# A cross-attention kernel: a reordered first stage with filler products, and a tail shared by two engines

**Profile.** How to read it: one execution, slowest core, us unless ns; L and a number is a source line. 1 busy time by engine, 2 the same in 40 slices (tenths; PEclk the granted TensorE clock), 3 DMA queues, 4 the chain that set the end, 5 groups by cost and what they waited for, 6 DMA issues and landing times.

```text
span 122.6 us, 2340 instructions; the slowest of 8 cores (119.5 to 122.6 us)
## 1 busy us (share of the span) xinstructions
PE 105.4 (86%) x984; PEld 92.7 (76%) x984; DVE 59.2 (48%) x96; ACT 59.2 (48%) x111; POOL 15.0 (12%) x17
## 2 busy tenths in 40 slices
PE   5856763934999989999999999999999999999861
PEld 5745753933997977987997898799789879889660
DVE  0220223023026966956961992696299169628301
ACT  4323131031044964945927663592676458067710
POOL 2000002000024060050060031007002400000000
PEclk9995555555569999999999999999999999999998
DMA  2989994000000000000000000000000000000001
GB/s 48 261 254 325 354 332 179 0 0 0 5 0 0 0 0 5 0 0 0 8 3 0 0 5 0 0 0 5 0 0 0 5 0 0 5 0 0 0 5 43
DMA packets 2458, 5.65 MB, mean 46 GB/s; under 512 B 272, under 2 KB 784, under 8 KB 2320
## 3 DMA queue, kind: packets, MB, share of 16 engines
q1 hardware_dynamic: 2016, 4.98, 13.0%
q10 hardware_dynamic: 432, 0.53, 1.6%
HBM read 5.37 MB, written 0.13 MB: 45 GB/s over the span
## 4 chain that ended last, share of the span: by engine, by line
PE 75%; issue 16%; ACT 3%; DVE 2%; POOL 1%; POOLq 0%; DVEq 0%; ACTq 0%
PE ps L408 38%; PE ps L513 12%; PE ps L486 10%; PE ps L499 8%; PE ps L447 5%; PE ps L417 2%; ACT probs_T L283 2%; DVE c_hl L329 1%; DVE xnT L378 0%; ACT k_hl L266 0%; ACT v L283 0%; POOL rstd L233 0%; ACT c_hl L288 0%; DVE osb L399 0%; DVE xn L369 0%
## 5 line engine op out<-in xcount | busy, mean ns | idle before, releaser
L408 PE MATMUL ps<-c_hl,wk_hl 128*128 128x512 f32 (+1 forms) x108 | 27.0, 401 | 8.0 <-DVE c_hl L329 8.0
L408 PEld LDWEIGHTS ps<-c_hl,wk_hl 128*128 128x128 f32 x108 | 20.1, 210 | 14.4 <-issue 8.2
L408 PE MATMUL ps<-wv_hl,c_hl 128*128 128x256 f32 x192 | 29.4, 315 | 1.0 <-DVE wv_hl L329 1.0
L408 PEld LDWEIGHTS ps<-wv_hl,c_hl 128*128 128x128 f32 x192 | 28.5, 224 | 1.7 <-DVE wv_hl L329 1.2
L387 DVE TENSOR_REDUCE minus_max<-ps 128x1 f32<-128x1024 f32 x16 | 18.8, 1219 | 18.5 <-PE ps L486 18.5
L278 ACT ACTIVATE probs<-ps,minus_max 128x1024 f32<-128x1024 f32 x16 | 17.9, 1120 | 11.6 <-DVE minus_max L387 11.6
L283 ACT COPY probs_T<-ps 128x512 f32<-128x512 f32 x32 | 16.5, 599 | 4.1 <-PE ps L499 4.0
L513 PE MATMUL ps<-probs_T,v 128*64 128x128 f32 x256 | 16.1, 276 | 0.8 <-ACT probs_T L283 0.8
L513 PEld LDWEIGHTS ps<-probs_T,v 128*64 128x64 f32 x256 | 14.0, 137 | 2.1 <-ACT probs_T L283 0.8
L486 PE MATMUL ps<-k_hl,q_hl 64*128 64x512 f32 x96 | 13.3, 404 | 0.0
L329 DVE TENSOR_TENSOR k_hl<-ps,k_hl 128x512 fp32r<-128x512 f32 x16 | 10.3, 683 | 4.8 <-ACT k_hl L266 4.8
(11 more groups left out here) (35 smaller groups left out, 59.8 us busy)
## 6 DMA issues: line engine op xcount, KB each, us to landing
c_raw<-ctx SPq DMA_DIRECT2D x4, 256.0 KB, 5.8
wq_raw<-wq SPq DMA_DIRECT2D x2, 512.0 KB, 9.6
wo_raw<-wo SPq DMA_DIRECT2D x1, 1024.0 KB, 13.3
wv_raw<-wv SPq DMA_DIRECT2D x3, 256.0 KB, 10.1
wk_raw<-wk SPq DMA_DIRECT2D x2, 384.0 KB, 10.6
wv_raw<-wv ACTq DMA_DIRECT2D x1, 256.0 KB, 5.9
x_and_nw<-x ACTq DMA_DIRECT2D x1, 129.0 KB, 7.7
wk_raw<-wk ACTq DMA_DIRECT2D x1, 128.0 KB, 3.9
```

The lines of the kernel that those rows point to most:

```text
L408: last = mm(dst, lhs(l, c), rhs(r, c), start=(m == 0), stop=(m == len(terms) - 1))
```

**Starting point.**

| what | before |
|---|---|
| time, median of 3 runs (range) | 123.69 us (123.6 to 124.33) |
| the profiled execution's own time | 124.41 us |
| its span, slowest core (all cores) | 122.6 us (119.5 to 122.6) |
| TensorE matmul busy | 105.4 us (86%) |
| VectorE, ScalarE busy | 59.2 us (48%) each |
| mean granted TensorE clock of the cores | 0.884 (the slowest core) to 0.958 |

**Computes.**

```python
var = mean(square(x), axis=-1)
normed = x * rsqrt(var + 1e-6) * norm_w                 # x: 2 x 512 x 256
q, k, v = heads(normed @ wq), heads(c @ wk), heads(c @ wv)  # c: 2 x 1024 x 256
attn = softmax(q @ k.T)                                 # 16 heads of 64
out = x + merge(attn @ v) @ wo
```

**Patch.** All loads of the first stage go to SyncE's queue in a new order. The first key columns become four units of 256 columns, each with its own bank. The plan casts context pieces earlier relative to the copies of finished units. A product takes its terms by parts, and in the first stage each part has its own wait. Six products of the identity, which nobody reads, stand between the first units, and there are ten at the start where there were nine. In the tail, two of the four copies of the last head pair go to VectorE, and the output product of a step starts on the high part.

```diff
-    WARM_UP = 9
+    WARM_UP = 10
...
         def K(t):
-            return [("K", t, i) for i in range(KH)]
...
 
-        plan = [("wk", 0), ("c", 0), ("KP", 0), ("wv", 0), *V(0, 0), ("c", 1), ("K", 0, 0), *V(0, 2), ("x",), ("c", 2),
-                ("KP", 1), *V(0, 4), ("c", 3), ("K", 0, 1), ("X",), ("Q", 0), ("wk", 1), *V(0, 6), ("wv", 1),
+
+
+        plan = [("wk", 0), ("c", 0), ("wv", 0), ("K", 0, 0), ("c", 1), ("x",), ("c", 2), *V(0, 0), ("K", 0, 1),
+                ("c", 3), *V(0, 2), ("K", 0, 2), ("X",), *V(0, 4), ("K", 0, 3), ("Q", 0), ("wk", 1), *V(0, 6), ("wv", 1),
...
+        FILLERS = {("V", 0, 0): 2, ("K", 0, 1): 1, ("V", 0, 2): 1, ("K", 0, 2): 1, ("K", 0, 3): 1}
+        KEYS = [u for u in UNITS if u[0] == "K"]
 
         def number(*unit):
             return UNITS.index(unit)
...
-            queue.dma_start(wv_raw[:, i].rearrange("p c m -> p (c m)"), wv[i]).then_inc(ld_wv[i], 16)
+        def key_columns(t, i):
+
+            width = KW if t == 0 else BANK
+            return slice(width * i, width * i + width)
...
-            for i in range(KQ):
-                load_c(i)
+            load_wk(0)
+            load_c(0)
+            load_wv(0)
+            load_c(1)
+            sp.dma_start(x_and_nw[:], x_nw).then_inc(ld_x, 16)
+            load_c(2)
+            load_c(3)
             load_wq(0)
-            load_wk(sp, 1)
-            load_wv(sp, 1)
-            load_wk(sp, 2)
-            load_wv(sp, 2)
+            load_wk(1)
+            load_wv(1)
+            load_wk(2)
+            load_wv(2)
             load_wq(1)
-            load_wk(sp, 3)
-            load_wv(sp, 3)
+            load_wk(3)
...
-            load_wk(act, 0)
-            load_wv(act, 0)
-            act.dma_start(x_and_nw[:], x_nw).then_inc(ld_x, 16)
 
             def keys_hi(t, h):
                 n = number("K", t, h)
-                cols = slice(BANK * h, BANK * h + BANK)
+                cols = key_columns(t, h)
                 act.wait_ge(*ready(n))
                 if t >= 2 and h == 0:
                     act.wait_ge(s_ready, 2 * (t - 2) + 2)
-                nc.scalar.copy(k_hl[:, 0, t % 2, cols], bank(n)).then_inc(k_hi, 1)
+                nc.scalar.copy(k_hl[:, 0, t % 2, cols], bank(n)[:, 0:cols.stop - cols.start]).then_inc(k_hi, 1)
 
...
                         act.wait_ge(*ready(number("PV", t - 1)))
+                    if t == NT - 1 and half == 1:
+                        continue
...
-                cols = slice(BANK * h, BANK * h + BANK)
-                dve.wait_ge(k_hi, KH * t + h + 1)
-                lo(k_hl[:, 1, t % 2, cols], bank(n), k_hl[:, 0, t % 2, cols]).then_inc(aux_free[BANKS[n]], 1)
+                cols = key_columns(t, h)
+                dve.wait_ge(k_hi, KEYS.index(("K", t, h)) + 1)
+                lo(k_hl[:, 1, t % 2, cols], bank(n)[:, 0:cols.stop - cols.start],
+                   k_hl[:, 0, t % 2, cols]).then_inc(aux_free[BANKS[n]], 1)
 
...
                     normalise(*i)
+                elif what == "T" and i[0] >= NH - 2 and i[1] == 1:
+
+                    h, half = i
+                    n = number("T", h, half)
+                    dve.wait_ge(*ready(n))
+                    nc.vector.tensor_copy(probs_T[:, h % 2, :, rows(half)],
+                                          bank(n).rearrange("p (k q) -> p k q", q=DK)).then_inc(aux_free[BANKS[n]], 1)
                 elif what == "PV":
...
-            def split_product(dst, lhs, rhs, chunks):
-                terms = [(l, r, c) for c in range(chunks) for l, r in SPLIT]
+            def split_product(dst, lhs, rhs, chunks, need):
+
+                terms = [(l, r, c) for l, r in ((0, 0), (1, 0), (0, 1)) for c in range(chunks)]
                 for m, (l, r, c) in enumerate(terms):
+                    if c == 0 and (l, r) in need:
+                        for wait in need[l, r]:
+                            pe.wait_ge(*wait)
                     last = mm(dst, lhs(l, c), rhs(r, c), start=(m == 0), stop=(m == len(terms) - 1))
                 return last
 
             def output(tiles, n):
                 for t in tiles:
-                    pe.wait_ge(*freed(number("PV", t)))
+                    pe.wait_ge(ctx_hi, t + 1)
                     if t in [a for a, _ in WO_GROUPS]:
                         pe.wait_ge(wo_lo, group_of(WO_GROUPS, t) + 1)
                     for l, r in SPLIT:
+                        if l == 1:
+                            pe.wait_ge(*freed(number("PV", t)))
                         last = mm(bank(n)[:, 0:D], ctx_hl[:, l, t], wo_hl[:, r, t], start=(t == 0 and (l, r) == SPLIT[0]),
                                   stop=(t == NT - 1 and (l, r) == SPLIT[-1]))
                 return last
 
-            def keys(t, h, first, quarters):
-                part = slice(first, first + quarters)
-                return split_product(bank(number("K", t, h)).rearrange("p (g k) -> p g k", k=KW)[:, part],
-                                     lambda l, c: wk_hl[:, l, t, c],
-                                     lambda r, c: c_hl[:, r, KQ // KH * h + part.start:KQ // KH * h + part.stop, c], DC)
+            def idle_products(count):
+
+                for _ in range(count):
+                    mm(S[1][:, 0, 0:P], ident[:], ident[:], start=True, stop=True)
 
             pe.wait_ge(const, 2)
-            for _ in range(WARM_UP):
-                mm(AUX[NA - 1][:, 0:P], ident[:], ident[:], start=True, stop=True)
+            idle_products(WARM_UP)
 
             for what, *i in plan:
+                idle_products(FILLERS.get((what, *i), 0))
...
-                elif what == "KP":
-                    h = i[0]
-                    if before(number("K", 0, h)) is not None:
-                        pe.wait_ge(*freed(before(number("K", 0, h))))
-                    pe.wait_ge(wk_lo[0], 1)
-                    pe.wait_ge(c_lo, KQ // KH * h + 1)
-                    keys(0, h, 0, 1)
                 elif what == "K":
                     t, h = i
                     if t == 0:
-                        pe.wait_ge(c_lo, KQ // KH * (h + 1))
-                        keys(0, h, 1, 1).then_inc(aux_ready, 1)
+                        need = {(0, 0): [(wk_hi, 1), (c_hi, h + 1)], (1, 0): [(wk_lo[0], 1)], (0, 1): [(c_lo, h + 1)]}
                     else:
-                        pe.wait_ge(wk_lo[group_of(WK_GROUPS, t)], 1)
-                        keys(t, h, 0, KQ // KH).then_inc(aux_ready, 1)
+                        need = {(0, 0): [(wk_lo[group_of(WK_GROUPS, t)], 1)]}
+                    cols = key_columns(t, h)
+                    pieces = slice(cols.start // KW, cols.stop // KW)
+                    split_product(bank(n)[:, 0:cols.stop - cols.start].rearrange("p (g k) -> p g k", k=KW),
+                                  lambda l, c: wk_hl[:, l, t, c], lambda r, c: c_hl[:, r, pieces, c], DC,
+                                  need).then_inc(aux_ready, 1)
                 elif what == "V":
                     g, first = i
-                    if first == 0:
-                        pe.wait_ge(wv_lo[g], 1)
                     for m in range(2):
                         group, k = divmod(first + m, KW // P)
+                        need = {}
                         if g == 0:
-                            pe.wait_ge(c_lo, group + 1)
+                            need = {(0, 0): [(c_hi, group + 1), (wv_hi, 1)], (1, 0): [(c_lo, group + 1)],
+                                    (0, 1): [(wv_lo[0], 1)]}
+                        elif first == 0:
+                            need = {(0, 0): [(wv_lo[g], 1)]}
                         last = split_product(bank(n)[:, VW * m:VW * m + VW], lambda l, c: c_hl[:, l, group, c, P * k:P * k + P],
...
                     for half in range(KH):
-                        pe.wait_ge(*freed(number("K", t, half)))
+                        for unit in KEYS:
+                            if unit[1] == t and key_columns(*unit[1:]).start // BANK == half:
+                                pe.wait_ge(*freed(number(*unit)))
                         for m, (l, r) in enumerate(SPLIT):
```

More of the change, by code:

```diff
@@ L138, in K @@
         def K(t):
-            return [("K", t, i) for i in range(KH)]
+            return [("K", t, i) for i in range(KH)] if t < NT else []
         def scores(t):
             return [("S", t), *E(2 * t), *K(t + 1), *E(2 * t + 1)]
-        plan = [("wk", 0), ("c", 0), ("KP", 0), ("wv", 0), *V(0, 0), ("c", 1), ("K", 0, 0), *V(0, 2), ("x",), ("c", 2),
-                ("KP", 1), *V(0, 4), ("c", 3), ("K", 0, 1), ("X",), ("Q", 0), ("wk", 1), *V(0, 6), ("wv", 1),
+        plan = [("wk", 0), ("c", 0), ("wv", 0), ("K", 0, 0), ("c", 1), ("x",), ("c", 2), *V(0, 0), ("K", 0, 1),
+                ("c", 3), *V(0, 2), ("K", 0, 2), ("X",), *V(0, 4), ("K", 0, 3), ("Q", 0), ("wk", 1), *V(0, 6), ("wv", 1),
                 *scores(0), ("wk", 2), *V(1, 0, 2),
@@ L155, in cross_attention_program @@
                 *T(5), *scores(6), *V(3, 4, 6), ("PV", 5),
```

(45 more changed lines are left out.)

**Effect.** Run time went down by 14.3%.

The changed kernel takes 106.11 us (median, 105.73 to 106.16); the kernel before took 123.77 us beside it. The ratio is 0.8571, with a 95% interval of 0.8544 to 0.8598: 17.7 us less. The profiled execution took 106.16 us, with core spans of 103.7 to 104.4 us where those of before were 119.5 to 122.6.

What follows compares the result with a forecast made beforehand. The prediction took the kernel, where the change acts, to be bound by a chain of orders, not the amount of work. Its sum was 123.7 - 12 (first stage) - 1.1 (tail), about 110.5 us, with 107 to 115.5 in eight cases of ten.

Steps and rivals of the forecast that it cites:

- What bounds the stage: First stage, first product to first scores: bound by a chain of orders, not work; ScalarE's late casts leave TensorE idle 1.92 us.
- Where the scores begin on the slowest core: End of the first stage: scores at 29 us at half clock, 20 at full; 23.5 taken against 36.31, about 12 us saved.
- The price of the full-clock case: First stage at full clock: start at about 6 us, about 12 us of products, 2 of waits and fillers, scores at 20.
- The tail: Last head pair's copies shared with VectorE, 2.05 to about 1.2 us; output started on high part saves 0.3; together about 1.1.
- The middle: Between first stage and tail: order unchanged and TensorE full, so no saving was counted.
- The way to a slower end: A core keeps half clock into the middle, taking back 14 us: about 124.5 us; a slower result was given 0.02.

**Why the prediction was wrong.**

The main cause of the measured 17.7 us: in the first stage ScalarE no longer holds back the casts of the context behind copies of finished units, so TensorE does not idle, and because it does not idle it keeps its full clock. The first scores begin at 18.9 us instead of 36.3 on the slowest core, and nothing behind them but the tail is shorter. Moving the casts (and the row norm) alone, in the kernel before, took the time to 0.8974 of it; the whole change takes it to 0.8571. The idle time itself is the larger cost, the clock the smaller: with the old gaps filled by unread products, at full clock, the median core's first scores came at 28.9 us instead of 34.5, and in the changed kernel they come at 18.6.

- **What bounds the stage: right.** The prediction named a chain of orders and not the amount of work: ScalarE casts the next context piece only after it has copied out the unit before it. The old order's gaps of 1.92, 3.16 and 2.01 us before key parts are absent when only the casts and the row norm are moved. That the low clock is a cost of the idle time, which the prediction assumed, was shown by filling the old gaps with unread products: the clock rose to 0.99 to 1.00, and the time fell to 0.9541 of that before, 118.1 us.
- **Where the scores begin on the slowest core: wrong, and this step failed.** The prediction took 20 us for a stage at full clock and 29 for one at half clock, and then chose 23.5 between them, on the ground that the slowest of eight cores counts. No core lost the clock: from 6.5 to 60 us all eight show 1.00, and the scores begin at 18.3 to 19.1 us. The choice was 4.6 us too late (23.5 against 18.9), and the forecast of 110.5 us less 4.6 is 105.9. Between the warm-up products and the first scores the longest idle time of TensorE on the slowest core is 0.89 us, before its first key part.
- **The price of the full-clock case: a term too large.** About 12 us of products, 2 of waits and fillers and a start at 6 us made 20. Measured were 12.3 us from the first product at 6.58 us to the first scores, fillers in it: the 14 us of products, waits and fillers were 1.7 too many. The low end of the range, 107 us, was this case, so the range had no room for what came.
- **Why the clock held.** With the casts and the row norm alone moved, two waits stayed: on the slowest core 2.06 us for the low part of the value weights and 1.79 us for the transposed norm. There the clock was 0.72 from 10 to 15 us and 0.70 from 20 to 25, behind these waits, and the scores began at 24 us, near the 23.5 that the prediction had taken. The change takes away these two waits as well, as a product starts on the high parts and the transpose stands before the last key part. The Trainium skill's page "TensorE: Matmul & The Clock Gate", section "HAM oscillation — how this bites in real kernels", says that waits for data between groups of products throttle TensorE anew, and that a kernel whose work is much longer than its waits stays warm; in kind both traces agree (0.50 before, 1.00 after, with the same work in the first stage). The fillers were not what did it: with them taken out and nine warm-up products the cores' mean clocks were 0.994 to 1.000 and the time 105.1 us.
- **The tail: right in kind, a little too large.** Sharing the last copies with VectorE and starting the output product on the high part was to save 1.1 us. On the slowest cores 0.84 came, from the last scores to the end 13.78 us instead of 14.62; by the medians of the eight cores it is 1.0.
- **The middle: right.** From the first scores to those of the last step it takes 71.74 us against 71.67, at a clock of 1.00 in both. The way to a slower end, a core at half clock into the middle, did not come about.

With the measured start of the scores and the measured tail (0.26 us less saved than forecast), the prediction's own sum reads 110.5 - 4.6 + 0.26 = 106.2 us; measured were 106.1.

What is not separated: which of the waits by parts, the earlier transpose and the smaller key units gives how much of the last 4 us of the first stage (first scores of the median core at 22.6 us with the casts and the row norm alone moved, 18.6 with the whole change). That the waits by parts and the earlier transpose remove the two waits is argued from the trace, in which they are gone; neither was tried alone. Open is also why some cores kept the clock through a wait and others not: with the casts and the row norm alone moved, all eight cores idled 1.79 us before the queries, and these lasted 3.2 to 3.4 us on three cores and 2.02 on five.

**What to carry to other kernels.**

Where an engine that feeds TensorE works through a list in order, look for a preparation of the next input that stands behind the copy of a result: moving it ahead removes the wait, and here the half clock that followed from it. List every wait of TensorE that the new order keeps. Where hardly any idle time is left (here at most 0.89 us on a core, before the first key part), the full-clock case is the likeliest, and the forecast should stand near it: here the middle between the cases was where no core of the changed kernel was. Where longer waits are left, a middle is possible, as with the casts and the row norm alone moved, where the scores began at 20.4 to 24.0 us. Unread products show well whether a low clock comes from idle time; here, once the waits were gone, they only cost.

**What the runs showed of the hardware.**

The idle times of the old order, 1.92, 3.16 and 2.01 us, were the same on all eight cores of the kernel before, whatever TensorE's clock: the 3.16 us came after a value unit of 1.60 us on core 1 and of 2.76 us on core 6. They are filled by ScalarE's and VectorE's work; in the first of them a copy of 0.59 us, a cast of 0.62 and a low part of 0.69 follow one another. Half clock stretched TensorE's products (a value unit from 1.60 to 2.76 us) and left the gaps between them as they were, so the two costs add up and can be priced apart.

The length of a wait did not by itself tell whether the products behind it were slow. With the casts and the row norm alone moved, the first value unit lasted 1.69 us after an idle time of 1.40 us on core 5, and 2.93 us after one of 0.76 us on core 7. Core 7 shows a granted clock of 1.00 there all the same, so the lengths of the products are to be read beside the clock; what stretched them on this core is open.
